# A vision tower with routed experts on one core: the 13 filler products between the last attention pair and the gathers are taken out

**Profile.** How to read it: one execution, slowest core, us unless ns; L and a number is a source line. 1 busy time by engine, 2 the same in 40 slices (tenths; PEclk the granted TensorE clock), 3 DMA queues, 4 the chain that set the end, 5 groups by cost and what they waited for, 6 DMA issues and landing times.

```text
span 158.3 us, 3428 instructions
## 1 busy us (share of the span) xinstructions
PE 144.5 (91%) x1364; PEld 126.5 (80%) x1364; DVE 69.4 (44%) x211; ACT 61.0 (39%) x165; POOL 28.5 (18%) x47
## 2 busy tenths in 40 slices
PE   7895999999968999988999999999999999999950
PEld 4674777667756777877999999999998999999830
DVE  0022889999999886773231111020255111111260
ACT  0302275697676653024751523425033061430210
POOL 8213302785273300151000000000000000000000
PEclk9999999999999997799999999999999999999998
DMA  5999418001531996000060583929260000000022
GB/s 142 389 380 419 197 30 278 0 16 36 162 144 29 350 426 284 2 0 0 8 261 0 188 346 110 420 39 406 97 257 0 0 4 0 0 2 4 0 78 79
DMA packets 7119, 22.10 MB, mean 140 GB/s; under 512 B 1056, under 2 KB 4160, under 8 KB 5056
## 3 DMA queue, kind: packets, MB, share of 16 engines
q1 hardware_dynamic: 5808, 20.38, 34.7%
q10 hardware_dynamic: 1296, 1.51, 2.7%
HBM read 20.64 MB, written 0.62 MB: 134 GB/s over the span
## 4 chain that ended last, share of the span: by engine, by line
PE 79%; DVE 6%; issue 5%; DMA 2%; POOL 2%; ACT 2%; ACTq 0%; POOLq 0%
PE psum L962 79%; DMA xps<-xp_dram 2%; DVE hb L941 2%; POOL pr L301 2%; ACT L536 1%; DVE mx L623 1%; DVE xn L597 1%; ACT xnT L379 1%; DVE nt L582 0%; DVE shared L754 0%; DVE stat L570 0%; POOL xv L288 0%; POOL hb L295 0%; DVE tokT L762 0%; DVE h L559 0%
## 5 line engine op out<-in xcount | busy, mean ns | idle before, releaser
L536 ACT ACTIVATE km<-psum,b1s 128x160 f32<-128x160 f32 x64 | 24.9, 393 | 40.4 <-PE psum L962 35.2
L962 PE MATMUL psum<-tokT,w1s 128*128 128x160 f32 x256 | 38.0, 300 | 0.9 <-DVE tokT L762 0.7
L962 PEld LDWEIGHTS psum<-tokT,w1s 128*128 128x128 f32 x256 | 35.5, 190 | 1.4 <-issue 0.9
L962 PE MATMUL psum<-km,w2s 128*128 128x160 f32 x256 | 35.9, 299 | 0.0
L962 PEld LDWEIGHTS psum<-km,w2s 128*128 128x128 f32 x256 | 35.2, 190 | 0.2 <-issue 0.2
L928 DVE TENSOR_SCALAR xps<-psum,b2s 128x120 f32<-128x120 f32 x16 | 5.5, 343 | 50.5 <-PE psum L962 50.5
L962 PE MATMUL psum<-wls,xps 128*114 128x256 f32 (+1 forms) x72 | 20.9, 431 | 0.5 <-DMA xps<-xp_dram 0.5
L962 PEld LDWEIGHTS psum<-wls,xps 128*114 128x114 f32 (+1 forms) x72 | 13.0, 194 | 5.0 <-DMA xps<-xp_dram 1.3
L301 POOL TENSOR_TENSOR pr<-pr,wrec 128x608 f32<-128x608 f32 x8 | 9.7, 1208 | 8.7 <-DVE wrec L644 8.5
L559 DVE TENSOR_TENSOR h<-psum,add_a 114x256 f32<-114x256 f32 (+1 forms) x6 | 2.5, 422 | 11.9 <-POOL add_a L271 9.8
L379 ACT ACTIVATE xnT<-psum 128x228 f32<-128x228 f32 (+1 forms) x12 | 4.1, 338 | 8.8 <-PE psum L962 8.7
(11 more groups left out here) (88 smaller groups left out, 168.9 us busy)
## 6 DMA issues: line engine op xcount, KB each, us to landing
w1s<-w_dram SPq DMA_DIRECT2D x8, 1024.0 KB, 6.8
w2s<-w_dram SPq DMA_DIRECT2D x8, 1024.0 KB, 5.4
xps<-xp_dram SPq DMA_DIRECT2D x3, 342.0 KB, 6.1
vz<-xv SPq DMA_DIRECT2D x32, 19.0 KB
wls<-wl_dram SPq DMA_DIRECT2D x2, 256.0 KB, 4.0
xps<-xp_dram SPq DMA_DIRECT2D x2, 228.0 KB, 7.6
out_dram<-hb SPq DMA_DIRECT2D x4, 114.0 KB
xps<-xp_dram ACTq DMA_DIRECT2D x2, 171.0 KB, 4.2
```

The costliest lines, as they stand in the source:

```text
L536: nc.scalar.activation(gT[:, e % 2, c, :], bank[F1_BANK[i % 4]][:, 0:SLOTS], ACT.Gelu, bias=b1s[:, e * NH + c:e * NH + c + 1]).then_inc(ge ...
L962: return nc.tensor.matmul(out_, lhsT, rhs, start=start, stop=stop, **kw)
```

**Timings so far.**

| what | value |
|---|---|
| timed runs, median (lowest to highest) | 167.72 us (167.47 to 168.86) |
| the profiled execution, its own time | 160.14 us |
| its span in the trace | 158.3 us |
| its mean granted clock | 0.985 |
| TensorE matmuls busy | 144.5 us, 91% of the span |
| TensorE weight loads busy | 126.5 us, 80% |
| VectorE busy | 69.4 us, 44% |
| ScalarE busy | 61.0 us, 39% |
| GpSimd busy | 28.5 us, 18% |

**Reference program.**

```python
h = tok(x)                                   # patches @ W + positions
h = h + attn(layernorm(h))                   # 16 heads of 16, causal
h = h + ffn(layernorm(h))
# ffn: experts choose tokens
scores = softmax(x @ router_w)               # 8 experts
gate, idx = top_k(scores^T, 10)              # 10 tokens of each picture for each expert
y = gelu(x[idx] @ w1 + b1) @ w2 + b2         # 256 -> 1024 -> 256
out = zeros.at[idx].add(y * gate)
```

**Change tried.** The helper `keep_warm` and its four calls are removed; nothing else is moved. With the helper goes its wait for VectorE's last subtraction of a row maximum (`sub_done`).

```diff
-            def keep_warm(n, free):
-
-                pe.wait_ge(sub_done, PAIRS)
-                for _ in range(n):
-                    mm(bank[free][:, 0:128], ident, ident)
-
...
             attention_out(4)
             weigh_values(7)
-            keep_warm(1, S0)
             pe.wait_ge(lg_done, 1)
             attention_out(5)
...
             transpose_rows(4, 1)
-            keep_warm(1, S0)
             route(4)
             pe.wait_ge(lg_done, 3)
             transpose_rows(5, 1)
-            keep_warm(1, S0)
             route(5)
             pe.wait_ge(lg_done, 4)
             spread_router(0)
-            keep_warm(10, S0)
             slots_back(0)
             pe.wait_ge(lg_done, 5)
             spread_router(1)
```

**Outcome.**

| | kernel before | without the 13 fillers |
|---|---|---|
| timed runs, median (lowest to highest) | 168.22 us (167.47 to 168.86), 4 runs | 171.50 us (170.89 to 171.78), 4 runs |
| profiled execution, its own time | 160.14 us | 171.78 us |
| its span | 158.3 us | 169.5 us |
| its mean granted clock | 0.985 | 0.885 |

A forecast was written before the change was run, and what follows sets the result against it. The prediction took a chain between VectorE and TensorE (ten best, slots_back, select, gathers) as the bound. Its terms, -0.8 + 2.0 + 0.4 = +1.6 us, gave 169.3 us, range 167.2 to 171.8 us.

The forecast's parts named there:

- The direction: Whole kernel without the fillers: slower, +1.6 us; slower by over 1% had chance 0.48, within 1% 0.45, faster 0.07.
- the mechanism: TensorE before the gathers: idle without the ten fillers, so its halved clock returns only through the gathers themselves.
- the sum: Whole kernel: -0.8 us queueing, +2.0 us gathers and +0.4 us small products make +1.6 us.
- the loss in the gathers: Gathers from near 66 us: about 4 us of them needed to bring the clock back, 2.0 us lost.
- the first expert products: Expert layers after the gathers: may be slow too if all gathers stay at half; no size given.
- Queueing behind the fillers: Before slots_back: without the ten fillers it starts about 0.8 us earlier, on the path.
- The small products: Ahead of the gathers, slots_back and the second spread: about 0.4 us lost at the low clock.
- all gathers at half: Gathers: the clock stays at half through all of them, total near +3.5 us; no separate chance given.
- The single fillers: Three single fillers in TensorE's waits for ScalarE's copies: given no effect.

**Why the prediction was wrong.**

The prediction was 169.3 us, slower by 1.6 us, in a range up to 171.8 us; the kernel took 171.50 us against 168.22 us, slower by 3.3 us. The direction and the mechanism were right. What failed is the sum: the loss in the gathers was put too small, and the first expert products were put at nothing.

**Main cause.** The kernel is slower because TensorE's clock stays at half through most of the gathers. Between the last attention pair and the gathers TensorE mostly waits for VectorE's selection. The ten fillers before `slots_back` kept it busy there, so that its clock, at half in that stretch, came back before the gathers. Without them it comes back only in the gathers, which all other work waits for. Ten executions were traced, five of kernels with the ten and five of kernels without them. With the ten the clock was back ahead of the gathers in all five, in four while the ten ran and in one 0.7 us after them; without the ten it came back in the gathers, in all five. The first sixteen matmuls of the gathers took 3.51 us in each of the five traces with the ten and 5.35 to 6.32 us in the five without. With the ten fillers put back alone they took 3.51 us, and with no filler 6.32 us, in two traces that agree within 0.25 us up to there. With the attention before kept at the full clock by twelve other fillers, the kernel took 163.95 us with all 13, 164.05 us with the ten alone, 165.62 us with the three single ones alone and 165.81 us with none. The Trainium skill says, under TensorE: Matmul & The Clock Gate, "What's actually happening", that the clock gate follows how busy TensorE has lately been and has two levels, 1.2 and 2.4 GHz; the traces agree on the levels, with granted clocks of 0.50 and 1.00.

**Queueing behind the fillers, 0.8 us saved: nearly right.** With the ten alone, `slots_back` started 0.95 us after its data was there, and without any filler 0.05 us after. Net of the half clock in `slots_back`, 0.68 us reached the path. This term varies as well, since fillers at half clock take longer. From the start of the copy to the start of `select` it was 1.82 to 2.82 us in the five traces with the ten and 1.26 or 1.27 us in those without.

**Gathers, 2.0 us lost: the first part of the step that failed.** The estimate was that the clock would need about 4 us of the gathers to come back, from a low stretch of 3.4 us in one execution. In the trace of the changed kernel the gathers started at 73.72 us and the clock was back at 79.4 us, 5.7 us in, so the loss was 6.32 - 3.51 = 2.81 us. In a second profiled execution of it, where the clock fell at 62.6 us, it needed 5.0 us of them, and the loss was 2.43 us. Over all five traces without the ten the loss was 1.84 to 2.81 us. So 2.0 us is in reach of what can happen, but too small for both traces of the changed kernel.

**A second fall, put at nothing: the second part, and the larger one.** The prediction took the expert layers as work that only shifts with the last gather, and named slow first expert products as a possibility beyond the sum. The copies after the gathers leave TensorE idle again (0.68 us in one piece), and the clock was at half once more from 82.9 us: the first 32 matmuls of the experts took 6.26 us. From their start to the next group of products behind the gate transposes it was 89.13 - 82.64 = 6.49 us, against 86.02 - 80.74 = 5.28 us with the ten put back: 1.2 us. This fall is not shown to come from the change. Two of the five traces without the ten have it, and so has one of the five with them, a profiled execution of the unchanged kernel, at 76 us.

**The small products, 0.4 us lost: too large.** `slots_back` took 0.55 us in place of 0.33 us, which is 0.22 us on the path. The second spread took 0.46 us in place of 0.33 us, but it runs beside VectorE's first `select`: from the start of that to the first gather it was 0.47 us in both traces (73.25 to 73.72 us, and 74.17 to 74.64 us), so its 0.13 us cost nothing.

**The sum.** In the pair of traces it is -0.68 + 2.81 + 1.21 = 3.3 us, the small products being inside the first term, and the medians of the first comparison say 3.3 us as well. That they agree so well is partly luck, since two of the terms vary by up to a microsecond and the third is there in some executions only. A repeat of both kernels gave 2.15 us (170.95 against 168.80), and the two with the attention kept at the full clock 1.86 us (165.81 against 163.95). The stretch from the start of the copy that `slots_back` needs to the first expert product took 8.39 to 9.39 us in the traces with the ten and 9.68 to 10.65 us in those without, 1.5 us more by the medians. The size of the effect is thus known to about a microsecond only, and the part of the 3.3 us that is due to the few executions stays open. The other case that the prediction priced, all gathers at half, does not come to its +3.5 us either: -0.8 + 3.5 + 0.4 is 3.1 us with the first four groups, and about 4.5 us with the last two groups as well, whose gathers take 1.35 us at the full clock.

**The single fillers, nothing: holds** where the twelve other fillers kept the attention at the full clock (164.05 us without them, 163.95 us with them). In the plain kernel the times alone leave it open: with the three alone it took 168.52 us beside 168.93 us for the kernel before. But its trace shows the same loss as the other traces without the ten, with 5.50 us for the first sixteen matmuls of the gathers; that its median does not show it may come from the spread of the early stretch, which four executions can't settle.

**What the page before could not say.** Its execution took 160.14 us while the timed ones took 167.47 us and more. That gap was seen and not used. It was the clock: three of the profiled executions (of the plain kernel without fillers, and with the ten or the single ones alone) lost it at 47 to 49 us, where these kernels and the one before run the same instructions, before any filler, and ran the rest of the attention at half. No trace of the unchanged kernel has caught this fall; that it happens there too is taken from its mean clocks, 0.895 to 0.926 in six of seven further executions, at 167.17 to 171.56 us. With twelve fillers put there the kernel took 163.95 us, within 0.7 us from the fastest to the slowest, where the kernel before ranged from 159.96 to 171.43 us beside it. The early fall is the larger part, 6.2 us, of why the profiled spans differ by 11.2 us and the medians by 3.3 us only. A smaller part, 1.2 us, is a low stretch of 3.4 us from 14.6 us on. Eight of the ten traces have one that begins between 14 and 17 us, and the one on the page before does not.

**What to carry to other kernels.**

A filler pays where TensorE waits ahead of dense work on the critical path with its clock already low: price it by what the next dense work takes at either clock, against the queueing of the last fillers. When the profiled execution is far from the timed ones, look at the granted clock of more than one execution before any row is used as the usual case; here the page came from an execution 7 us and more shorter than the timed ones, and the low stretch of 3.4 us that was read from it was 10.2 us or longer in every trace without the ten. And a comparison with a spread of several microseconds should be made calm first, by holding the disturbing stretch, and then repeated; where traces are at hand, the one stretch that the change touches can be compared across all of them.

**What the runs showed of the hardware.**

The clock fell while TensorE had only short waits. From 44 to 50 us of the changed kernel it was busy 1.40, 1.43 and 1.20 us of every two, its waits were at most 0.6 us each, and the clock was at half from 48.7 us. Then it stayed there for 30.7 us, though TensorE was shown busy in all of 50 to 60 us.

The same work at the same pace does not always bring the fall. In the second trace of the unchanged kernel TensorE was busy 1.39, 1.44 and 1.20 us in the same three windows, and the clock held:

```profile
44.00:46.00 2.00, 1.39 (x60) 1.03 (x52) 1.73 (x4) 1.99 (x7) 1.92 (x3) 1.00 0.87 352
46.00:48.00 2.00, 1.44 (x57) 1.06 (x49) 2.00 (x7) 1.41 (x5) 1.28 (x2) 1.00 0.17 50
48.00:50.00 2.00, 1.20 (x43) 0.89 (x37) 2.00 (x5) 1.31 (x5) 1.04 (x3) 1.00 0.05 14
```

So what decides is not in the instructions alone. One kernel without fillers lost the clock at 48.7 us in one execution and at 62.6 us in another, after a low stretch from about 14.7 us in both, and took 171.78 and 163.89 us. The Trainium skill says in TensorE: Matmul & The Clock Gate, "What's actually happening", that the gate's observation does not restart with the kernel, so that the transition shifts between runs by about half a microsecond. The traces agree that it shifts, but here it is 13.9 us, and the measurement decides; one such shift is worth more than the whole change.
